# Expert tiles of a mixture-of-experts layer in pairs of one expert, with the first product transposed

### What does this kernel compute?

```python
x = x + gnn(layernorm(x), src, dst)          # two sage layers
...
logits = xf @ Wg
topv, topi = top_k(logits, 2)
gate_w = softmax(topv)
h = relu(einsum('td,edh->teh', xf, W1) + b1[None])
y = einsum('teh,ehd->ted', h, W2) + b2[None]
mu = mean(y); var = mean((y - mu) ** 2)      # over the last axis
y = (y - mu) / sqrt(var + 1e-05) * gamma[None] + beta[None]
y_sel = take_along_axis(y, topi[:, :, None], axis=1)
out = sum(gate_w[:, :, None] * y_sel, axis=1)
x = x + out                                  # xf = layernorm(x)
```

### What does the change do?

Tiles are handled in pairs, both of one expert; for this the count of tiles of each expert is rounded up to even (before, only the total was), and the spare tile's list repeats rows that are masked out. The rows of a pair's two tiles are transposed side by side into one operand of 256 columns. The first product keeps blocks of W1 (128 x 128) as the stationary operand and moves the 256 columns, so h comes out transposed and is not transposed again; its scaling moves into the relu, which now takes 256 columns at a time. The second product is as before, per tile, into one of two PSUM banks. The order of the work on each engine is written anew, per pair.

```diff
-            m_h, m_yb, m_n, m_ng = (store_all[:, i] for i in range(4))
-            m_hr = store_all[:, 6].rearrange("p (k n) -> p k n", k=KC)
+            m_yb2, m_n, m_ng = store_all[:, 4:6], store_all[:, 2], store_all[:, 3]
+            m_hr = store_all[:, 21:23].rearrange("p a (k n) -> p (a k) n", k=KC // 2)
             gbb = store_all[:, 7:13].rearrange("p (r i) d -> p r i d", r=2)
-            m_xT = sbc(c3, "m_xT", [P, 2, KC, P], F16)
+            m_xT = sbc(c3, "m_xT", [P, 2, KC, 2 * P], F16)
...
-        mxT_p, mh_p, mhT_p, my_p = (ps[:, i, :] for i in range(4))
+        mxT_p, my_p = ([ps[:, i + h, :] for h in range(2)] for i in (0, 4))
+        mh_p = ps[:, 2:4, :].rearrange("p a (k n) -> p (a k) n", k=KC // 2)
...
+            def pair_m(q, n):
+
+                fixed = isinstance(q, int)
+                for half in range(2):
+                    next_rows(q + 4 + half, half, n * 16 + 32)
+                if not fixed or q >= 2:
+                    for half in range(2):
+                        next_gates(q - 2 + half, half, None if fixed and q < 4 else n * 16 - 16)
+                if not fixed or q >= 4:
+                    places_and_first(q - 4)
+                if not fixed or q >= 2:
+                    for half in range(2):
+                        gather_gates(q - 2 + half, half)
+                for half in range(2):
+                    gather_x(q + 4 + half, half)
+                if not fixed or q >= 4:
+                    scatter(q - 3, 1)
+
+            def places_and_first(q):
+                if not (isinstance(q, int) and q == 0):
+                    alone(pool, M["scat"], 16 * q)
+                for half in range(2):
+                    next_places(q + half, half)
+                scatter(q, 0)
...
-            def x_hi(q):
+            def x_hi(q, half, pairs):
                 act.wait_ge(M["xT"], q + 1)
-                act.wait_ge(M["h"], q)
-                act.activation(m_xT[:, 0].rearrange("p k n -> p (k n)"), mxT_p, ACT.Identity, scale=UP).then_inc(M["xHi"], 1)
-
-            def h_copy(q):
-                act.wait_ge(M["h"], q + 1)
-                act.wait_ge(M["hT"], q)
-                act.activation(m_h, mh_p, ACT.Identity, scale=h_sc[:, 0:1]).then_inc(M["hc"], 1)
-
-            def h_relu(q, e):
-
-                act.wait_ge(M["hT"], q + 1)
-                act.wait_ge(M["hLo"], q)
+                act.wait_ge(M["h"], pairs)
+                act.activation(m_xT[:, 0, :, half * P:(half + 1) * P], mxT_p[half].rearrange("p (k n) -> p k n", k=KC),
+                               ACT.Identity, scale=UP).then_inc(M["xHi"], 1)
+
+            def h_relu(n, e):
+
+                act.wait_ge(M["h"], n + 1)
+                act.wait_ge(M["hLo"], n * 2)
                 for k in range(KC):
                     bias = b1T[:, e, k:k + 1] if isinstance(e, int) else \
                         b1T[:, bass.ds(e, 1), k:k + 1].rearrange("p a k -> p (a k)")
-                    i = act.activation(m_hr[:, k, :], mhT_p[:, k * P:(k + 1) * P], ACT.Relu, bias=bias)
+                    i = act.activation(m_hr[:, k, :], mh_p[:, k, :], ACT.Relu, bias=bias, scale=h_sc[:, 0:1])
                 i.then_inc(M["hr"], 1)
 
-            def h_hi(q, half):
-                act.wait_ge(M["hr"], q + 1)
-                if not isinstance(q, int) or q >= 1:
+            def h_hi(q, half, pairs):
+                act.wait_ge(M["hr"], pairs)
+                if not isinstance(q, int) or q >= 2:
                     act.wait_ge(M["y"], q)
-                act.activation(m_hT[:, half, 0].rearrange("p k n -> p (k n)"), m_hr[:].rearrange("p k n -> p (k n)"),
-                               ACT.Copy).then_inc(M["hHi"], 1)
+                act.activation(m_hT[:, half, 0], m_hr[:, :, half * P:(half + 1) * P], ACT.Copy).then_inc(M["hHi"], 1)
...
-            def m_norm(q):
+            def m_norm(q, half):
                 act.wait_ge(M["b"], q + 1)
                 act.wait_ge(M["gam"], q)
-                act.activation(m_n, m_yb, ACT.Identity, bias=m_b[:, 0:1],
+                act.activation(m_n, m_yb2[:, half], ACT.Identity, bias=m_b[:, 0:1],
                                scale=m_rg[:, 0:1]).then_inc(M["norm"], 1)
...
+            def pair_m(q, n):
+                fixed = isinstance(q, int)
+                if not fixed or n >= 1:
+                    h_hi(q - 1, 1, n)
+                if not fixed or n >= 2:
+                    m_norm(q - 4, 0)
                     m_sqrt(q - 3)
-                h_copy(q)
-                x_hi(q + 1)
-                if not isinstance(q, int) or q >= 3:
-                    m_norm(q - 3)
-
-            for q in range(4):
-                if q == 3:
+                    m_norm(q - 3, 1)
+                for half in range(2):
+                    x_hi(q + 2 + half, half, n + 1)
+                h_relu(n, 0 if fixed and n == 0 else expert_of(q))
+                h_hi(q, 0, n + 1)
+                if not fixed or n >= 1:
+                    m_sqrt(q - 2)
...
             def lists(es, out):
-                pstep(dve.tensor_tensor(lst_d[:, es], lall[:, es, 1:TE + 1], lall[:, es, 0:TE], ALU.subtract))
-                pstep(dve.tensor_tensor(lst_v[:, es], lst_d[:, es], valid[:, es], ALU.mult))
-                return dve.scalar_tensor_tensor(out=out, in0=lst_v[:, es], scalar=float(MID), in1=lall[:, es, 0:TE],
+
+
+                before, own = lall, lall[:, es, 1:TE + 1]
+                for last in (False, True):
+                    pstep(dve.tensor_tensor(lst_d[:, es], own, before[:, es, 0:TE], ALU.subtract))
+                    pstep(dve.tensor_tensor(lst_v[:, es], lst_d[:, es], valid[:, es], ALU.mult))
+                    if not last:
+                        dve.tensor_copy(lst_a[:, es, 0:1], lall[:, es, 0:1])
+                        pstep(dve.tensor_tensor(lst_a[:, es, 1:TE + 1], lst_v[:, es], lall[:, es, 0:TE], ALU.add))
+                        before = lst_a
+                return dve.scalar_tensor_tensor(out=out, in0=lst_v[:, es], scalar=float(MID), in1=lst_a[:, es, 0:TE],
...
+            cstep(dve.tensor_copy(t_odd[:], ntile[:]))
+            cstep(dve.tensor_scalar(t_odd[:], t_odd[:], 1, None, ALU.bitwise_and))
+            cstep(dve.tensor_tensor(ntile[:], t_odd[:], ntile[:], ALU.add))
...
+            def moments_of(q, e, half, landed, before=None):
+                add_b2(q, e, half, before)
+                m_stats(q, half)
+                m_gate(q, e, half, landed)
+                m_moments(q)
+
+            def result_of(q, e, half, before=None):
+                times_gamma(q, e)
+                plus_beta(q, e, half, before)
...
+            def pair_m(q, n):
                 fixed = isinstance(q, int)
+                if not fixed or n >= 1:
                     e, e_before = experts_at(q - 2)
+                if not fixed or n >= 2:
+                    moments_of(q - 3, e_before, 1, n * 16 - 16)
+                if not fixed or n >= 1:
+                    h_lo(q - 1, 1)
+                if not fixed or n >= 2:
+                    result_of(q - 4, e_before, 0)
+                    m_scales(q - 3, 1)
+                    result_of(q - 3, e_before, 1)
                 for half in range(2):
+                    x_lo(q + 2 + half, half)
+                if not fixed or n >= 1:
+                    moments_of(q - 2, e, 0, n * 16)
+                h_lo(q, 0)
+                if not fixed or n >= 1:
+                    m_scales(q - 2, 0)
...
 
             def x_t_m(q, half, landed):
                 pe.wait_ge(M["x"][half], landed)
-                pe.wait_ge(M["xLo"], q)
+                if not (isinstance(q, int) and q < 2):
+                    pe.wait_ge(M["xLo"], q - 1)
                 for k in range(KC):
-                    i = pe.transpose(mxT_p[:, k * P:(k + 1) * P], m_x2[:, half, k * P:(k + 1) * P], ident[:])
+                    i = pe.transpose(mxT_p[half][:, k * P:(k + 1) * P], m_x2[:, half, k * P:(k + 1) * P], ident[:])
                 i.then_inc(M["xT"], 1)
 
-            def product_m(out_ap, w, lhs):
-
+            def mm1(n, w):
+
+                pe.wait_ge(M["hr"], n)
+                pe.wait_ge(M["xLo"], n * 2 + 2)
+                for j in range(KC):
+                    for k in range(KC):
+                        for a, b in ((0, 0), (1, 0), (0, 1)):
+                            i = pe.matmul(mh_p[:, j, :], w(b, k, j), m_xT[:, a, k, :], start=k == 0 and (a, b) == (0, 0),
+                                          stop=k == KC - 1 and (a, b) == (0, 1))
+                i.then_inc(M["h"], 1)
+
+            def mm2(q, w, half, before=None):
+                if not (isinstance(q, int) and q < 2):
+                    pe.wait_ge(M["yb"], q - 1 if before is None else before)
+                pe.wait_ge(M["hLo"], q + 1)
                 for k in range(KC):
                     for a, b in ((0, 0), (1, 0), (0, 1)):
-                        i = pe.matmul(out_ap, lhs[:, a, k, :], w(b, k), start=k == 0 and (a, b) == (0, 0),
```

(194 more changed lines are left out.)

76 lines of the change are left out of this document (23 added, 53 removed).

### Where does the old version spend its time?

How to read it: one execution, slowest core, us unless ns; L and a number is a source line. 1 busy time by engine, 2 the same in 40 slices (tenths; PEclk the granted TensorE clock), 3 DMA queues, 4 the chain that set the end, 5 groups by cost and what they waited for, 6 DMA issues and landing times.

```text
span 2845.7 us, 55722 instructions
## 1 busy us (share of the span) xinstructions
PE 2329.1 (82%) x11308; PEld 1313.9 (46%) x11309; DVE 1656.6 (58%) x3841; ACT 850.4 (30%) x1611; POOL 1938.0 (68%) x2228
## 2 busy tenths in 40 slices
PE   1188888887878887898888888888887999999996
PEld 0044444444444443455555555555554444445452
DVE  8756666555555543354545444454546777777775
ACT  6511111112222111111111111111114655566563
POOL 0377777777777775777777777777744666666664
PEclk9999999999999998899999999999998999999998
DMA  7678888889999876888888888888873655565443
GB/s 272 233 234 284 282 291 290 254 280 336 324 328 335 260 239 191 295 265 260 268 255 267 258 265 260 263 259 264 262 217 81 133 110 96 121 122 115 89 86 63
DMA packets 239135, 648.10 MB, mean 228 GB/s; under 512 B 46392, under 2 KB 48114, under 8 KB 235976
## 3 DMA queue, kind: packets, MB, share of 16 engines
q0 software_dynamic: 151472, 464.79, 57.4%
q10 hardware_dynamic: 66804, 129.34, 12.6%
q1 hardware_dynamic: 20772, 53.11, 5.6%
HBM read 552.17 MB, written 94.92 MB: 227 GB/s over the span
## 4 chain that ended last, share of the span: by engine, by line
POOL 45%; DMA 21%; issue 19%; PE 6%; DVE 4%; ACT 2%; SPq 1%; POOLq 1%; DVEq 0%; ACTq 0%
POOL store_all L761 43%; DMA out<-store_all,idx_s 11%; DMA store_all<-h_scratch,srcT 5%; DMA store_all<-xn_scratch,srcT 4%; PE ps L2079 2%; DVE store_all L1807 2%; DMA m_g<-gate_scratch,idx_g 1%; ACT store_all L895 1%; PE ps L1902 1%; ACT ln_out L895 1%; SPq L419 1%; PE ps L1932 1%; PE ps L1933 1%; POOL idx_g L780 0%; DMA xn_scratch<-store_all 0%
## 5 line engine op out<-in xcount | busy, mean ns | idle before, releaser
L761 POOL DMA_INDIRECT store_all<-xn_scratch,srcT x782 | 760.9, 973 | 346.3 <-issue 228.4
L1932 PE MATMUL ps<-store_all,sel 128*128 x1680 | 674.7, 402 | 299.6 <-SPq L650 285.9
L761 POOL DMA_INDIRECT store_all<-h_scratch,srcT x782 | 740.3, 947 | 256.3 <-issue 224.5
L1933 PE MATMUL ps<-store_all,sel 128*128 x1680 | 665.4, 396 | 0.0
L1932 PEld LDWEIGHTS ps<-store_all,sel 128*128 128x128 f16 x1680 | 171.1, 102 | 660.2 <-issue 600.6
L1902 PE MATMUL ps<-wts,sT 128*128 128x512 f32 x1176 | 419.3, 467 | 0.8 <-DVE sT L1440 0.8
L1902 PE MATMUL ps<-wts,aT 128*128 128x512 f32 x1176 | 416.2, 464 | 0.8 <-DVE aT L1446 0.8
L1403 DVE TENSOR_TENSOR sel<-ps,dstT 128x384 f16<-128x384 f32 (+2 forms) x602 | 303.0, 523 | 31.4 <-issue 24.4
L2079 PE MATMUL ps<-wts,m_xT 128*128 (+1 forms) x1224 | 290.1, 388 | 25.1 <-DVE m_xT L1706 23.1
L807 POOL DMA_INDIRECT out<-store_all,idx_s x102 | 165.0, 1618 | 196.6 <-DVE store_all L1807 167.9
L2079 PE MATMUL ps<-wts,m_hT 128*128 x1224 | 283.3, 381 | 6.6 <-DVE store_all L1770 5.7
(11 more groups left out here) (321 smaller groups left out, 3192.8 us busy)
## 6 DMA issues: line engine op xcount, KB each, us to landing
of_experts<-in_L_ffn_W ACTq DMA_DIRECT2D x66, 512.0 KB, 6.7
expert_weights_scratch<-store_all ACTq DMA_DIRECT2D x32, 512.0 KB, 5.5
wts<-expert_weights_scratch SPq DMA_DIRECT2D x32, 512.0 KB, 5.8
of_experts<-xn_scratch ACTq DMA_DIRECT2D x49, 256.0 KB
of_experts<-h_scratch ACTq DMA_DIRECT2D x49, 256.0 KB
store_all<-in_x ACTq DMA_DIRECT2D x49, 256.0 KB
store_all<-xn_scratch,srcT POOLq DMA_INDIRECT x782, 4.7
store_all<-h_scratch,srcT POOLq DMA_INDIRECT x782, 4.2
```

The source lines that it names most:

```text
L761: pool.indirect_dma_start(rows[:, t % SLOTS, :], None, rows_d, bass.IndirectOffsetOnAxis(ap=srcT[:, t:t + 1], axis=0)).then_inc(s_rows[t % ...
L1932: pe.matmul(agg_p[p], sel[:, s, :], row[:, 0:D], start=k == 0, stop=False)
L1933: pe.matmul(agg_p[p], sel[:, s, :], row[:, D:2 * D], start=False, stop=False) \
```

### How long did it take before?

| what | value |
|---|---|
| time, median of 3 | 2841.92 us (2841.27 to 2846.63) |
| span of the profiled execution | 2845.7 us |
| TensorE busy, share of the span | 2329.1 us, 82% |
| VectorE | 1656.6 us, 58% |
| ScalarE | 850.4 us, 30% |
| GpSimd | 1938.0 us, 68% |
| TensorE busy in the last nine of 40 slices (tenths) | 9 9 9 9 9 9 9 9 6 |
| VectorE there | 6 7 7 7 7 7 7 7 5 |
| ScalarE there | 5 5 6 6 6 6 5 6 3 |
| GpSimd there | 4 6 6 6 6 6 6 6 4 |

### What was expected?

VectorE's serial order was taken as the limit, TensorE just behind: 12.9 - 0.63 - 0.25 + 0.92 = 12.95 us per pair, no gain; padding to 53 pairs adds 28 us, lists some 2, hence 2871 us, range 2835 to 2892.

### Faster or slower?

Slower: a run takes 4.0% more time than it did.

The kernel after takes 2954.8 us (median, 2953.79 to 2959.42) where the one before takes 2841.6 us: a ratio of 1.0398, 95% interval 1.0382 to 1.0414. It is 113 us slower, four times the loss that was forecast.

A forecast was written before the change was run, and what follows sets the result against it.

The forecast's parts named there:

- The direction: Whole kernel: slower by over 0.2% at chance 0.72, within 0.2% at 0.06, faster by over 0.2% at 0.22.
- The step that failed: Expert stage: VectorE's serial order limits, no gain per pair, so padding decides: 53 x 12.95 = 686 against 658 us.
- TensorE, 11.3 to 12.3 us per pair: Expert stage: one of two transpose sets per tile removed, weight loads about hidden; TensorE just behind VectorE.
- The exposed normalisation, 0.92 us per pair: Pair's second tile: VectorE needs normalised rows at once; ScalarE starts 0.11 us after the last scale and needs 0.81.
- The register work saved on VectorE, 0.63 us per pair: Expert loop: idle time marked issue, 0.63 us per tile, is saved for one tile of each pair.
- VectorE at 12.95 us per pair: Expert stage, VectorE's serial order: 12.9 - 0.63 - 0.25 + 0.92 = 12.95 us per pair, no gain.
- the start of 12.9 us: Expert stage before: about 6.45 us per tile (400 us for 62 tiles), or 12.9 per two.
- 0.25: VectorE in the expert stage: about 0.25 us per pair saved in waits for other engines.
- Padding, 106 tiles and 28 us plus 2 us for the lists: Expert tiles: about half of eight experts odd, 53 pairs in place of 51, +28 us; longer list preparation some 2 us.

### Why was the prediction wrong, point by point?

The forecast was 2871 us, 29 us slower; it came out at 2954.8 us, 113 us slower. The direction was right and so was the price of padding as a whole, and an engine that the sum left out set the pace.

- **The main cause: the order of GpSimd's work within a pair.** This engine issues the gathers and the scatters, and each scatter waits until the one before has landed. After the change the two scatters of a pair stand at unequal distances: between the first and the second lie two gathers of gates and two of rows (7.0 us, so that the first landing is hidden), and behind the second there is little to do, so that its landing is waited for. 4.84 us of landing, 1.86 us to the next scatter and 7.02 us to the second one make a ring of 13.7 us per pair, and 13.87 us is the measured median distance between pairs, against 12.5 us for two tiles before. With only one gather of gates moved ahead of the scatter, into the wait for the landing, the kernel took 2904.7 us, 50 us less, and the pace was 12.92 us. With VectorE relieved of 1.03 us per pair instead it took 14 us less, and VectorE's median wait for the gates grew from 1.03 to 1.77 us.
- **The step that failed.** The prediction took VectorE's serial order as the limit, TensorE next, and then said that only padding decides: 53 pairs at 12.95 us, 686 us. GpSimd has no term in its sum. The starts of the first and of the last first product lay 746 us apart, 14.35 us per pair in the mean, 13.87 in the median. Before the change that engine waited 1.7 us per tile for VectorE (107.1 us over 62 tiles), so it was no limit then; but its ring is made of landing times and of the order of its issues, which the change rewrote. The trace of before already had every piece: a scatter that lands 4.9 us after its issue, and gathers of 1.0 us with 0.15 to 0.3 us of issue time before each.
- **TensorE, 11.3 to 12.3 us per pair:** right, at the low end. With the earlier gather and the relieved VectorE together, seven pairs in which TensorE had no idle time took 11.29 us each. (A first product of 48 matmuls of 256 columns took 5.41 us, two second products 5.34 us, two sets of transposes of x some 0.65 us each; these overlap at their ends and must not be added.) Before, TensorE was busy for 124.05 of the 125 us from 2675 to 2800 us, in 20 undisturbed tiles, and its waits for VectorE lay mostly at the slower tiles: there the two engines were level, where the prediction put TensorE just behind. Halving the moving columns cost nothing: (5.41 - 0.28) / 47 is 109 ns per matmul, and the 101 ns of a weight load hid behind it. The Trainium skill, in "TensorE: Matmul & The Clock Gate", section "Back-to-back issue gap", gives N / 2.4 + 2.5 ns for an isolated matmul gap, 109 ns for 256 columns; the trace agrees, in a stream of weight loads and matmuls.
- **The exposed normalisation, 0.92 us per pair:** right, 23.8 us in 27 pairs is 0.88.
- **The register work saved on VectorE, 0.63 us per pair:** wrong. One gap of 1.56 us stands at each turn of the loop (43.9 us in 28 pairs), in place of 0.63 us for each tile before (39.0 us over 62 tiles). The profile names ScalarE's normalisation as its releaser, but in the timeline that had ended at 2850.23 us, 0.64 us before VectorE went on, and the median of the gap keeps its 1.56 us in the kernels with other timing. In the gap VectorE's queue runs the branch of the loop, a load from a table and register work, from 2849.16 to 2850.81 us: it is issue time of the loop's turn. Before, the branch (2505.80 us) ran under a VectorE instruction of 0.75 us and was hidden; now the instruction ahead of it takes 0.16 us.
- **VectorE at 12.95 us per pair:** the number was met, 12.92 us once GpSimd was out of the way, but by luck. That this pace is VectorE's is shown: with it relieved on top of the earlier gather the pace fell to 12.55 us, though the kernel as a whole gained nothing (2907.4 us), as slower pairs near the loads of weights gave it back. The sum behind the number has errors that cancel. The saving of 0.63 us was a cost of 0.3; the start of 12.9 us was an average with the slower tiles at the changes of expert in it, where undisturbed pairs took 12.5; and 12.5 + 0.3 + 0.9 would be 13.7, so some 0.8 us fell away where the sum took off 0.25. VectorE's busy time is 0.3 of that (9.6 us per undisturbed pair before, 9.3 with the earlier gather); the rest lies in smaller gaps and is not broken down here.
- **Padding, 106 tiles and 28 us plus 2 us for the lists:** right as a whole. With padding alone the kernel before took 29 us more. The 106 tiles were a guess that came out, and the parts differ: 17 us more from the first to the last first product, and a start that came 9 us later, 3 of them in the graph layers and the other 6 in place of the 2 for the lists.

So of the 113 us, 29 are padding and about 50 are GpSimd's order. In the expert stage that order cost more: with the one gather moved, the starts of the first and of the last first product came 63 us closer together (683.1 against 746.1 us by the profiled executions), while the graph layers, untouched by the edit, ended 12 us later, for a reason that is not shown. The kernel with the earlier gather is still 31 us above the one with padding alone. By the profiled executions 6.5 us of that lie ahead of the first first product (2165.3 against 2158.8 us), and 25 us between its start and the end (738.9 against 714.0 us). VectorE's pace of 12.92 us per pair against some 12.55 makes 19 us of these 25 in 52 distances; the rest is not broken down.

That each scatter must wait for the one before is what closes the ring. The Trainium skill, in "DMA: Bandwidth & Descriptors", section "Rules for kernel authors", says that an accumulating transfer reads its destination and writes it later with nothing held in between, so that one has to wait for the earlier one's semaphore. No run here tried it without the wait. The same section advises to issue a transfer early, to work, and to wait for it late; the moved gather is work put between a scatter and the wait for its landing, and its 50 us agree.

### What carries over to other kernels?

When a change reorders several engines, write down the ring of each engine that issues transfers, landing times included, also of one that had slack before: slack belongs to an order of work, not to an engine. Where transfers must follow each other one by one, space them evenly and put the other issues behind each of them, so that no landing is met with nothing to do; here one such move was tried, and it was worth 50 us. A pace averaged over a stage hides the slower places in it; take the pace of undisturbed turns, and count the disturbed ones apart.

### What did the runs show of the hardware?

The granted clock of TensorE fell in a pair before which it had idled. Its matmuls in the kernel after (start, duration, idle time before), and busy time by stretch for the first product of the later pair and of the earlier one:

```profile
...
2845.69 5.41 PE L2120 MATMUL ps<-m_xT,wts 128*128 128x256 f16 x48 [1.68 <-DVE m_xT L1732]
...
2859.57 7.08 PE L2120 MATMUL ps<-m_xT,wts 128*128 128x256 f16 x48 [2.09 <-DVE m_xT L1732]
...
core 0: us, PE busy (x) PEld busy (x) DVE busy (x) ACT busy (x) POOL busy (x), PEclk, DMA share, GB/s
...
2859.50:2866.70 7.20, 7.13 (x50) 5.79 (x51) 4.41 (x13) 2.23 (x5) 5.03 (x8) 0.76 0.58 115
2845.60:2851.00 5.40, 5.31 (x49) 4.77 (x50) 2.70 (x9) 2.10 (x4) 4.49 (x5) 1.00 0.54 125
...
```

The first product that began at 2845.69 us, after 1.68 us of idle time, ran at a granted clock of 1.00 and took 5.41 us; the next one, after 2.09 us of idle time, ran at a mean of 0.76, between the two levels of 1.2 and 2.4 GHz, and took 7.08 us. The pace did not suffer: the next first product came 13.7 us later, where the distance before had been 13.9 us. GpSimd's ring was longer than TensorE's work even so. In this pair the lower clock is a consequence of waiting and no cause of the loss.
